# An attention and FFN block rebuilt: masked heads as 32-row fp32 scores instead of stacked split operands

## The chip, the cores and the metric

The kernel runs on one core of one Trainium2 chip. The metric is device time in microseconds. Before the change it is 88.12 us (median of 3 runs, 87.96 to 88.37).

## The reference, cut to what matters

The input x has 4 images of 128 channels and 16 x 16 = 256 positions (tokens), all in fp32. The block computes

```python
x = x + conv(ln_c(x))                # ln_c: over channels, eps 1e-6
# conv: t = layernorm over channels (eps 1e-5) * gamma + beta; t = t @ Wqkv.T + bqkv
#       8 heads of 16: S = Q K.T / 4; A = softmax(S); O = A V; O @ Wproj.T + bproj
t = tokens(x)
t = t + ffn(ln_t(t))                 # ln_t: over channels, eps 1e-5
# ffn: y = t @ w_lora.T; y @ W.T ; w_lora[o, j*16+k] = NF4[qidx[o, j*16+k]] * scales[o*8+j]
```

so per image 8 heads of a 256 x 256 score matrix with a row softmax, 32 heads in all, between two pairs of norms.

## The kernel before

The program is written engine by engine, with semaphores, and each engine's queue runs in the order of its code.

**Front.** Each image is transposed on PE (`x_turn`), its statistics are taken token by token on VectorE (`stats`, `normalize`), and it is transposed back and scaled (`t_turn`, `affine`). `project` (L639) makes K and Q. To get fp32 accuracy out of fp32r products, K and Q are split into a high and a low half (`split_hi`, L337 and L338; `split_lo`, L475), and 16 DMAs of 256 KB (`stack`, L240) lay four combinations of the halves (hi hi, hi lo, lo hi, lo lo) one below the other in `stk`, 16 rows per term and head. Rows 64 and 65 are for the maxima, the rest is filled with zeros or ones by GpSimd, ScalarE and VectorE.

**Scores.** A loop over steps `s` treats one head per step. `max_scores` (L674) computes queries x keys; VectorE takes the row maxima (`maxima`, L486). After four heads the negated maxima, split in two halves (L493, L495), are transposed on PE, copied by ScalarE (L407) and laid into `stk` by a DMA on SP's queue (L247). 11 steps (`LAG`) after its maxima, the same head's product is computed again as keys x queries, now with the maximum subtracted by the two extra rows (`exp_scores`, L725), and ScalarE takes the exponentials (L415). Group by group (4 heads) `values` (L738) multiplies with V and a column of ones, in four column groups of the array.

**Tail.** Per image the outputs are transposed on PE, divided by the sums (L569, L571), transposed again, projected and added to x (L799, L801), normalized token by token (L454 to L462), transposed (L616) and multiplied by the FFN's weight (L774, L775); SP stores the result (L219, L257). The FFN's two weights are multiplied once (`w2_t`, L765), after GpSimd has dequantized one: 16 selections (L291), a tree of four sums (L295) and a scaling (L298), which come behind GpSimd's fills (L271). The step `W2_STEP` is 23.

**Queues.** SP issues the loads in order (x image 0, Wqkv, x images 1 to 3, biases, Wproj, W, qidx, scales), then the stacks of images 0 to 2, then the groups' rows of maxima with the last image's stacks between them, then the stores. PE's clock is kept up in places by transposes of the identity (`keep_warm`).

Of the kernel before, what the change touches and what calls it, by code (L numbers as in the profile page):

```python
# [5 lines left out]
ALU = mybir.AluOpType  # L6
ACT = mybir.ActivationFunctionType
AX_X = mybir.AxisListType.X
F32 = mybir.dt.float32
F32R = mybir.dt.float32r  # L10
# [12 lines left out]
def metaformer_kernel(nc, x, gamma, beta, wqkv, bqkv, wproj, bproj, qidx, scales, wffn, out):  # L23
# [5 lines left out]

    B, C, HH, WW = x.shape
    T = HH * WW
    NH = 8
# [3 lines left out]
    TERMS = 4  # L42
    SROWS = TERMS * D
    MROWS = 2
    GH = 4
    NG = NH // GH
    NGRP = B * NG
    NB = B * NH
    NM, NX = 3, 2
    EARLY = 2  # L50
    LAG = 11
    TURN_MAX = 7
    DVE_FROM = NB
    BANKS = NX + NM
    NE = 12
    assert C == P and NT == 2 and D == 16 and T == 256
# [5 lines left out]
    with ExitStack() as ctx:  # L62
# [11 lines left out]
        xb = sb("xb", [P, B, T])  # L74
        ident = sb("ident", [P, P])
        gcol, bcol, bpcol = sb("gcol", [P, 1]), sb("bcol", [P, 1]), sb("bpcol", [P, 1])
        bvcol = sb("bvcol", [P, 1])
        bpv = sb("bpv", [P, 1])
        bqk = sb("bqk", [P, 2])
        wqkv_n = sb("wqkv_n", [P, 3, C])  # L80
        wproj_n, wffn_n = sb("wproj_n", [P, C]), sb("wffn_n", [P, C])
        wqk_t = sb("wqk_t", [P, 2, D, NH])
        wv_t = sb("wv_t", [P, NH, D])
        wx_t = sb("wx_t", [P, 2, C])
        wproj_t, wffn_t = wx_t[:, 0, :], wx_t[:, 1, :]
        qidx_i, qidx_f = sb("qidx_i", [P, C], I32), sb("qidx_f", [P, C])
        scale_s = sb("scale_s", [P, C // NF4_BLOCK])
        pick = sb("pick", [P, len(NF4), C])
        lora_s = sb("lora_s", [P, C // NF4_BLOCK, NF4_BLOCK])
        w2_t = sb("w2_t", [P, C])  # L90
        eps1, eps2 = sb("eps1", [P, 1]), sb("eps2", [P, 1])
        const = sb("const", [P, 2])
        st6 = sb("st6", [P, 2, B, NT, 6])
        mv = sb("mv", [P, 2, B, NT, 2])
        lnv = sb("lnv", [P, 2, B, NT])
        rstd = sb("rstd", [P, 2, B, NT])
        tn = sb("tn", [P, B, NT, C])
        tc = sb("tc", [P, B, T])
        KHI, KLO, QHI, QLO = range(4)
        hl = sb("hl", [P, B, 4, T], F32R)  # L100
        K, Q = 0, 1
        stk = sb("stk", [P, B, NH, 2, T], F32R)
        vp = sb("vp", [P, B, NT, NH, 32])
        mx = sb("mx", [P, 2, NT, GH])
        nm = sb("nm", [P, 2, NT, MROWS, GH], F32R)
        mt = sb("mt", [MROWS * GH, 2, T], F32R)
        ex = sb("ex", [P, NE, NT, T])
        os_ = sb("os_", [P, 2, NG, T])
        rden = sb("rden", [P, 2, NT, NH])
        on = sb("on", [P, 2, NT, NH, D])  # L110
        ot = sb("ot", [P, 2, T])
        t2n = sb("t2n", [P, 2, NT, C])
        t2c = sb("t2c", [P, 2, T])
        res = sb("res", [P, B, T])


        SE = pb("SE", [P, NX, NT * T])
        SM = pb("SM", [P, NM, NT * T])
        OB = pb("OB", [P, NG, T])
        TA = pb("TA", [P, 512])  # L120
        TB = pb("TB", [P, 512])

        def front(b):

            return (SE[:, 0, :], SE[:, 1, :], OB[:, :, :].rearrange("p g q -> p (g q)"), TA[:, :])[b]

        def qk_bank(b):

            return SM[:, b, :] if b < NM else TB[:, :]

        LAST_O, LAST_X1 = (TA[:, :], SM[:, 0, :]), (SM[:, 1, :], SM[:, 2, :])
        LAST_T2, LAST_F = (SE[:, 0, :], SE[:, 1, :]), (TB[:, :], OB[:, :, :].rearrange("p g q -> p (g q)"))

        def exp_bank(v):

            first = NB - LAG + 2
            if v < first:
                return SE[:, v % NX, :], (v - NX if v >= NX else None)  # L140
            i = (v - first) % BANKS
            before = v - BANKS if v - BANKS >= first else None
            if i < NM:
                return SM[:, i, :], before
            e = i - NM
            if before is None:
                before = max(w for w in range(first) if w % NX == e)
            return SE[:, e, :], before


        x_in = [sem(f"x_in{b}") for b in range(B)]
        wqkv_in, affine_in, bqk_in, bv_in = sem("wqkv_in"), sem("affine_in"), sem("bqk_in"), sem("bv_in")
        wproj_in, wffn_in, nf4_in, bproj_in = sem("wproj_in"), sem("wffn_in"), sem("nf4_in"), sem("bproj_in")
        ident_zero, ident_ok, eps_ok = sem("ident_zero"), sem("ident_ok"), sem("eps_ok")
        fill_act, const_ok = sem("fill_act"), sem("const_ok")
        fill_dve, fill_pool, pe_bpv, bpv_ok = sem("fill_dve"), sem("fill_pool"), sem("pe_bpv"), sem("bpv_ok")
        vones_ok, xb_ok = sem("vones_ok"), sem("xb_ok")
        nf4_step, lora_ok = sem("nf4_step"), sem("lora_ok")
        pe_w, w_ok, pe_w2, w2_ok, pe_wx, wx_ok = (sem(n) for n in ("pe_w", "w_ok", "pe_w2", "w2_ok", "pe_wx", "wx_ok"))
        pe_xt, bn1, mv1, ln1, r1, tn_ok = (sem(n) for n in ("pe_xt", "bn1", "mv1", "ln1", "r1", "tn_ok"))  # L160
        pe_tc, tc_ok, pe_qk, hi_ok, lo_ok = (sem(n) for n in ("pe_tc", "tc_ok", "pe_qk", "hi_ok", "lo_ok"))
        pe_v, v_ok = sem("pe_v"), sem("v_ok")
        stk_in = [sem(f"stk_in{b}") for b in range(B)]
        pe_max, max_ok, nmh_ok, nml_ok = sem("pe_max"), sem("max_ok"), sem("nmh_ok"), sem("nml_ok")
        pe_mt, mt_ok = sem("pe_mt"), sem("mt_ok")
        m_in = [sem("m_in0"), sem("m_in1")]
        pe_s, ex_ok, pe_av, os_ok = sem("pe_s"), sem("ex_ok"), sem("pe_av"), sem("os_ok")
        pe_on, rden_ok, on_ok, pe_ot, ot_ok = (sem(n) for n in ("pe_on", "rden_ok", "on_ok", "pe_ot", "ot_ok"))
        pe_x1, bn2, mv2, ln2, r2, t2n_ok = (sem(n) for n in ("pe_x1", "bn2", "mv2", "ln2", "r2", "t2n_ok"))
        pe_t2, t2c_ok, pe_f, res_ok = (sem(n) for n in ("pe_t2", "t2c_ok", "pe_f", "res_ok"))  # L170
        stored = sem("stored")

        (last_on, last_rden, last_norm, last_ot, last_otc, last_x1, last_bn, last_mv, last_ln, last_r, last_t2n,
         last_t2, last_t2c, last_f, last_res) = (sem("last_" + n) for n in (
             "on", "rden", "norm", "ot", "otc", "x1", "bn", "mv", "ln", "r", "t2n", "t2", "t2c", "f", "res"))


        def max_head(s):
            return s if s < NB else None

        def exp_head(s):
            return s - LAG if 0 <= s - LAG < NB else None

        def group(s, first):
            g, r = divmod(s - first, GH)
            return g if r == 0 and 0 <= g < NGRP else None

        def mt_group(s):

            return group(s, TURN_MAX)  # L190

        def nm_group(v):

            return group(v, GH)

        def av_group(s):

            return group(s, LAG + GH + 1)


        ON, OT, X1, NORM2, T2, FFN = 1, 3, 5, 6, 8, 10

        def tail(s, at):

            b, r = divmod(s - at - (LAG + NH + 1), NH)
            return b if r == 0 and 0 <= b < B - 1 else None

        LAST = NB + LAG + 1
        STEPS = LAST - NH + FFN + 1
        L = B - 1  # L210
        W2_STEP = LAG + NH + 4

        block = ctx.enter_context(nc.Block())
# [654 lines left out]
```

## Time and profile before

| | |
|---|---|
| time, median of 3 runs | 88.12 us |
| the profiled execution, first to last instruction | 86.5 us |
| PE busy | 61.8 us (71%), 439 products |
| VectorE busy | 48.0 us (56%) |
| ScalarE busy | 41.5 us (48%) |
| GpSimd busy | 27.8 us (32%) |
| moved by DMA | 5.78 MB, of these 0.92 MB read from and 0.52 MB written to HBM |

The profile has one span for the execution, and the runs are timed around it: their median is 1.6 us longer. A full fp32 product shows up as two records of its line (two passes), an fp32r product or an fp32 transpose as one. Passes overlap in the array, so the durations of PE's records are longer than the distance from one start to the next; the distances are what counts. The granted clock is shown as full before its first entry at 10.8 us.

### The profile page before, as it was taken

To read this page: it belongs to the slowest core of one execution; us is meant where nothing else is said; L and a number is where in the kernel's file an instruction comes from. 1 tells how busy PE (TensorE), PEld (TensorE's weight loads), DVE (VectorE), ACT (ScalarE), POOL (GpSimd) and SP (SyncE) were. 2 spreads that over 40 slices of the span, in tenths; PEclk is the share of its full clock that TensorE was granted. 3 is DMA by queue.
4 is the path that set the end of the run, shared out by engine and by line. 5 is a ranking of instruction groups with operands and counts; after the bars stand their busy time and mean duration, and the time that the engine had idled before them with its cause. 6 is when DMAs were issued, how large, how long until landed. Compare 5 with 4: busy or idle time off the path is not lost.

```text
span 86.5 us, 1317 instructions
## 1 busy us (share of the span) xinstructions
PE 61.8 (71%) x439; PEld 49.1 (57%) x439; DVE 48.0 (56%) x134; ACT 41.5 (48%) x94; POOL 27.8 (32%) x36
## 2 busy tenths in 40 slices
PE   3998997700299409300793969899999989959970
PEld 3886776500399209200783656669675868627940
DVE  4599464400099926600183666869896577377550
ACT  6835299520035360100273666676958687440430
POOL 6999998988899810000000000000000000000000
PEclk9999999998555975555569999999999999999998
DMA  0941009999999999999999600000000100100102
GB/s 19 272 93 44 0 4 170 111 114 114 120 110 117 114 113 120 111 115 116 115 113 114 68 8 4 0 4 8 4 0 26 38 4 8 61 0 0 61 0 61
DMA packets 6837, 5.78 MB, mean 67 GB/s; under 512 B 1264, under 2 KB 6320, under 8 KB 6832
## 3 DMA queue, kind: packets, MB, share of 16 engines
q1 hardware_dynamic: 6480, 5.71, 52.1%
q8 instruction: 3, 0.05, 0.3%
q10 hardware_dynamic: 288, 0.00, 0.2%
q14 instruction: 2, 0.02, 0.1%
q0 software_dynamic: 64, 0.00, 0.1%
HBM read 0.92 MB, written 0.52 MB: 17 GB/s over the span
## 4 chain that ended last, share of the span: by engine, by line
PE 52%; DMA 19%; issue 10%; DVE 10%; ACT 5%; POOL 1%; POOLq 0%; ACTq 0%
DMA stk<-mt 19%; PE SE L725 8%; PE SM L674 7%; PE OB L738 6%; PE TA L616 6%; PE SM L639 4%; PE SE L616 3%; PE SM L616 3%; PE TB L616 3%; DVE mx L486 2%; PE TB L774 2%; DVE t2n L462 2%; PE TB L801 2%; PE TB L775 1%; ACT ex L415 1%
## 5 line engine op out<-in xcount | busy, mean ns | idle before, releaser
L486 DVE TENSOR_REDUCE mx<-SM 128x2 f32<-128x512 f32 x32 | 21.3, 687 | 22.0 <-PE SM L674 21.7
L674 PE MATMUL SM<-stk 128*128 128x256 f32 x64 | 17.4, 377 | 8.7 <-issue 8.7
L415 ACT ACTIVATE ex<-SE 128x512 f32<-128x512 f32 x26 | 15.0, 594 | 14.0 <-PE SE L725 13.5
L674 PEld LDWEIGHTS SM<-stk 128*128 128x128 f32 x64 | 12.7, 247 | 10.5 <-issue 9.0
L725 PE MATMUL SE<-stk 128*128 128x256 f32 x52 | 12.0, 316 | 8.3 <-DMA stk<-mt 8.3
L725 PEld LDWEIGHTS SE<-stk 128*128 128x128 f32 x52 | 8.8, 210 | 9.3 <-issue 8.0
L291 POOL TENSOR_SCALAR pick<-qidx_f 128x128 f32<-128x128 f32 x16 | 10.2, 642 | 1.2
L271 POOL MEMSET stk<- 64x2048 f32 x5 | 9.0, 1800 | 0.3
L738 PE MATMUL OB<-ex,vp 128*32 128x256 f32 x128 | 8.6, 385 | 0.7 <-ACT ex L415 0.7
L407 ACT ACTIVATE mt<-TA 8x256 fp32r<-8x256 f32 x8 | 2.9, 364 | 6.4 <-PE TA L616 6.4
L616 PE MATMUL SE<-ident 128*128 128x128 f32 x21 | 5.4, 330 | 0.0
L738 PEld LDWEIGHTS OB<-ex,vp 128*32 128x32 f32 x128 | 3.3, 109 | 3.3 <-ACT ex L415 1.1
L295 POOL TENSOR_TENSOR pick<-pick 128x1024 f32<-128x1024 f32 (+3 forms) x4 | 4.8, 1212 | 0.3
L639 PE MATMUL SM<-tc,wqk_t 128*128 128x256 f32 x12 | 4.8, 486 | 0.0
L616 PE MATMUL SM<-ident 128*128 128x128 f32 x13 | 3.5, 425 | 1.5 <-POOL ident L264 1.5
L475 DVE SCALAR_TENSOR_TENSOR hl<-SM,bqk,hl 128x256 fp32r<-128x256 f32 x6 | 2.6, 480 | 3.3 <-ACT hl L338 3.3
L415 ACT ACTIVATE ex<-SM 128x512 f32<-128x512 f32 x6 | 3.3, 588 | 1.6 <-PE SM L725 1.6
L616 PE MATMUL TA<-ident,nm 128*8 128x128 f32 x16 | 3.4, 295 | 1.0 <-DVE nm L495 0.5
L344 ACT ACTIVATE vp<-TA 128x256 f32<-128x256 f32 x1 | 0.4, 383 | 7.5 <-PE TA L648 7.5
L311 ACT ACTIVATE stk<-const 64x2048 fp32r<-64x2048 f32 x2 | 3.8, 1906 | 0.0
L616 PEld LDWEIGHTS SM<-ident 128*128 128x128 f32 x13 | 2.7, 226 | 1.5 <-POOL ident L264 1.5
L616 PEld LDWEIGHTS SE<-ident 128*128 128x128 f32 x21 | 3.2, 163 | 0.0
(137 smaller groups left out, 104.3 us busy)
## 6 DMA issues: line engine op xcount, KB each, us to landing
stk<-hl SPq DMA_DIRECT2D x16, 256.0 KB, 13.6
xs<-in_x_dram SPq DMA_DIRECT2D x4, 128.0 KB, 2.7
out_dram<-res SPq DMA_DIRECT2D x3, 128.0 KB, 1.7
wqkv_n<-in_L_conv_Wqkv_dram SPq DMA_DIRECT2D x1, 192.0 KB, 2.9
stk<-mt SPq DMA_DIRECT2D x8, 8.0 KB
out_dram<-res SPq DMA_DIRECT2D x2, 64.0 KB, 1.6
wproj_n<-in_L_conv_Wproj_dram SPq DMA_DIRECT2D x1, 64.0 KB, 2.3
wffn_n<-in_L_ffn_W_dram SPq DMA_DIRECT2D x1, 64.0 KB, 2.3
```

The lines of the kernel that those rows point to most:

```text
L271: pool.memset(stk[SROWS:P, b, :, part, :].bitcast(F32), value).then_inc(fill_pool, 1)
L291: pool.tensor_scalar(pick[:, k, :], qidx_f[:, :], float(k), value, ALU.is_equal, ALU.mult).then_inc(nf4_step, 1)
L295: pool.tensor_tensor(pick[:, 0:half, :], pick[:, 0:half, :], pick[:, half:2 * half, :], ALU.add).then_inc(nf4_step, 1)
L311: act.activation(stk[SROWS:P, b, :, part, :], const[SROWS:P, which:which + 1].unsqueeze(2).to_broadcast([P - SROWS, NH, T]), ACT.Copy).the ...
L407: act.activation(mt[:, g % 2, :], TA[0:MROWS * GH, 0:T], ACT.Copy).then_inc(mt_ok, 1)
L415: act.activation(ex[:, v % NE, :, :].rearrange("p t q -> p (t q)"), exp_bank(v)[0], ACT.Exp, scale=float(D) ** -0.5).then_inc(ex_ok, 1)
L486: dve.tensor_reduce(mx[:, g % 2, :, v % GH], SM[:, v % NM, :].rearrange("p (t k) -> p t k", t=NT), AX_X, ALU.max).then_inc(max_ok, 1)
L616: return pe.transpose(dst, src, ident[:, :])
L639: last = pe.matmul(qk_bank(b)[:, i * T:(i + 1) * T], wqk_t[:, part, :, :].rearrange("c d h -> c (d h)"), tc[:, b, :], start=True, stop=True)
L674: last = pe.matmul(SM[:, v % NM, t * T:(t + 1) * T], stk[:, b, h, Q, t * P:(t + 1) * P], stk[:, b, h, K, :], start=True, stop=True)
L725: last = pe.matmul(bank[:, t * T:(t + 1) * T], stk[:, b, h, K, t * P:(t + 1) * P], stk[:, b, h, Q, :], start=True, stop=True)
L738: last = pe.matmul(OB[32 * i:32 * i + 32, gi, :], vp[:, b, t, GH * gi + i, :], ex[:, (GH * g + i) % NE, t, :], start=(t == 0), stop=(t == ...
```

## The change

The kernel is written anew. What stays is the order of the loads' kind, the dequantization on GpSimd, the steps with lagging exponentials and the multiplication with V in column groups.

- *Channel-major norms.* Nothing is transposed any more. With `cmat` = identity - 1/128 a product centres all tokens of an image over the channels (`centre`), ScalarE squares it, a product with `jmat` = 1/128 gives the variance in every row (`variance`), ScalarE takes logarithm and exponential, VectorE scales (`norm1`). The second norm does the same (`xc2`, `sq2`, `y`), with `cmat` folded into the FFN's weight (`w2c_t`).
- *Masked heads.* K and Q keep their 128 channels. For each parity `e` of the heads `K1[:, b, e]` and `Q2[:, b, e]` keep 16 of each 32 rows and have zeros in the others, except one row: 1 in K1, and in Q2 the row of negated maxima, brought by four DMAs per group (one per head). So a head's product is an fp32 product over 32 rows, in one of four row groups, and the bias is added by the mask. ScalarE and VectorE mask image 0, GpSimd (`mask`) images 1 to 3: four operations per image, of 128 x 256, with a scale and a bias column.
- *Steps.* A step treats a unit of two heads (16 units; heads of row groups 0 and 1, or 2 and 3). `scores(s)` issues the four products of unit `s` for the maxima first, then the four products of the unit of step `s - LAG` (LAG = 4), in the other two row groups, for the exponentials. Three banks for maxima, two for exponentials. VectorE transposes a group's maxima by 32 x 32 blocks.
- *Tail.* The attention output is block-transposed on VectorE, divided on GpSimd (VectorE for the last image), transposed back (`ot`), and then projected, centred and multiplied in the steps `x1_of`, `xc2_of` and `y_of`, one step apart. PE has no `keep_warm` after the start.
- *GpSimd's order.* Six selections; at step 2 the masks of image 1 and then the other ten selections, the tree and the scaling; at step 6 the masks of image 2; at step 10 those of image 3.
- *PE's waits.* Step 7 waits for the dequantized weight, step 8 for the masks of image 2.

The diff replaces most lines; these are the ones that the prediction speaks of:

```diff
+            def mask(b):
+                pool.wait_ge(kq_ok, b)
+                pool.wait_ge(kqb_ok, 2)
+                for e in range(2):
+                    pool.tensor_scalar(K1[:, b, e, :], kq[:, b % 2, 0, :], keep2[:, e:e + 1], kb2[:, e:e + 1],
+                                       ALU.mult, ALU.add).then_inc(k1_ok, 1)
+                    pool.tensor_scalar(Q2[:, b, e, :], kq[:, b % 2, 1, :], keep2[:, e:e + 1], qb2[:, e:e + 1],
+                                       ALU.mult, ALU.add).then_inc(q2_ok, 1)
+            picks(0, 6)
+            for s in range(END + 1):
+                b = qk_of(s - 1)
+                if b is not None:
+                    mask(b)
+                if s == 2:
+                    picks(6, len(NF4))
...
+            for g in range(NGRP):
+                b, e = divmod(g, 2)
+                sp.wait_ge(mxt_ok, g + 1)
+                row = 16 * (1 - e)
+                for i in range(NR):
+                    sp.dma_start(Q2[32 * i + row:32 * i + row + 1, b, e, :], mxt[i::16, g % 2, :]).then_inc(m_in[g % 2], 16)
...
+            def scores(s):
+                u, v = (s if s < NU else None), exp_unit(s)
+                if u is not None:
+                    g = group_of(u)
+                    b, e = divmod(g, 2)
+                    n = 2 * u
+                    if u % 2 == 0:
+                        pe.wait_ge(k1_ok, g + 1)
+                        pe.wait_ge(q2_ok, g + 1)
+                    if n + 1 >= NM:
+                        pe.wait_ge(max_ok, n + 2 - NM)
...
+                if u is not None:
+                    for t in range(NT):
+                        for k, i in enumerate(row_groups(u)):
+                            r = slice(32 * i, 32 * i + 32)
+                            last = pe.matmul(M[:, (n + k) % NM, t * T:(t + 1) * T], Q2[r, b, e, t * P:(t + 1) * P],
+                                             K1[r, b, e, :], start=True, stop=True)
...
+                if v is not None:
+                    if (s - LAG) % 2 == 0:
+                        pe.wait_ge(m_in[gv % 2], 64 * (gv // 2 + 1))
+                    for t in range(NT):
+                        for k, i in enumerate(row_groups(v)):
+                            if w >= NX and t == 0:
+                                pe.wait_ge(ex_ok, w + 1 + k - NX)
+                            r = slice(32 * i, 32 * i + 32)
+                            last = pe.matmul(E[:, (w + k) % NX, t * T:(t + 1) * T], K1[r, bv, ev, t * P:(t + 1) * P],
+                                             Q2[r, bv, ev, :], start=True, stop=True)
...
+            for s in range(END + 1):
+                if s < STEPS:
+                    scores(s)
...
+                if s == BPV_STEP:
+                    pe.wait_ge(wx_ok, 1)
+                    pe.wait_ge(b3_ok, 1)
+                    pe.matmul(OB[:, 0, 0:1], wproj_t, b3[:, 2:3], start=True, stop=True).then_inc(pe_bpv, 1)
+                if s == W2_STEP:
+                    pe.wait_ge(lora_ok, 1)
...
+                b = qk_of(s)
+                if b is not None:
+                    pe.wait_ge(xn_ok, b + 1)
+                    project(XA[:, 0, :], b, 1).then_inc(pe_k, 1)
+                    project(XA[:, 1, :], b, 0).then_inc(pe_q, 1)
+                g = av_of(s)
+                if g is not None:
+                    attend(g)
+                b = x1_of(s)
+                if b is not None:
+                    pe.wait_ge(ot_ok, b + 1)
```

In these lines W2_STEP is 7, image b's projections (`qk_of`) stand in step 4b - 3, `attend` of group g in step 2g + 6, `x1_of` of image b in step 4b + 9.

## Rows read from the trace of the kernel before

**Rows 1.** The page's 40 slices: busy tenths, granted clock, DMA share.

```profile
PE   3998997700299409300793969899999989959970
...
PEclk9999999998555975555569999999999999999998
DMA  0941009999999999999999600000000100100102
```

**Rows 2.** The chain that ended last: start us, us, what.

```profile
9.85 0.85 PE SM L639 x2
...
11.27 0.43 PE SM L639 x2
...
17.06 6.09 issue
...
29.81 11.74 DMA stk<-mt
...
56.44 0.24 PE SM L674 x2
...
84.19 0.29 DVE res L602
```

**Rows 3.** Windows: length, each engine's busy us (instructions), clock, DMA share, GB/s.

```profile
17.00:23.20 6.20, 0.11 (x2) 0.08 (x1) 0.00 (x0) 0.77 (x3) 5.51 (x9) 0.83 1.13 114
23.20:41.70 18.50, 9.11 (x44) 8.23 (x44) 9.51 (x18) 4.63 (x8) 6.79 (x8) 0.59 1.12 115
41.70:46.00 4.30, 3.81 (x18) 3.47 (x18) 2.69 (x6) 2.64 (x5) 0.00 (x0) 0.62 1.09 115
46.00:70.00 24.00, 21.96 (x214) 16.57 (x214) 16.59 (x46) 16.20 (x37) 0.00 (x0) 1.00 0.16 22
```

**Rows 4.** GpSimd's timeline: start us, us, engine, line, operation, shapes, count.

```profile
13.55 11.34 POOL L291 TENSOR_SCALAR pick<-qidx_f 128x128 f32<-128x128 f32 x16
24.98 5.08 POOL L295 TENSOR_TENSOR pick<-pick 128x1024 f32<-128x1024 f32 x4
...
28.79 0.75 POOL L295 TENSOR_TENSOR pick<-pick 128x256 f32<-128x256 f32 x1
...
30.14 0.40 POOL L298 TENSOR_TENSOR lora_s<-pick,scale_s 128x128 f32<-128x128 f32 x1
```

**Rows 5.** The timelines of PE and ScalarE around two hand-overs, one after another.

```profile
15.52 1.10 PE L639 MATMUL TB<-tc,wqk_t 128*128 128x256 f32 x4 [0.90 <-ACT bpv L363]
...
16.66 0.47 ACT L337 ACTIVATE hl<-TB,bqk 128x256 fp32r<-128x256 f32 x1 [1.01 <-PE TB L639]
...
47.72 1.07 PE L738 MATMUL OB<-ex,vp 128*32 128x256 f32 x16
48.72 0.39 PE L674 MATMUL SM<-stk 128*128 128x256 f32 x1
```

**Rows 6.** Groups by line: shapes, count, busy us, mean ns, idle before.

```profile
L486 DVE TENSOR_REDUCE mx<-SM 128x2 f32<-128x512 f32 x32 | 21.3, 687 | 22.0 <-PE SM L674 21.7
L415 ACT ACTIVATE ex<-SE 128x512 f32<-128x512 f32 x26 | 15.0, 594 | 14.0 <-PE SE L725 13.5
...
L475 DVE SCALAR_TENSOR_TENSOR hl<-SM,bqk,hl 128x256 fp32r<-128x256 f32 x6 | 2.6, 480 | 3.3 <-ACT hl L338 3.3
...
L526 DVE COPY os_<-OB 128x256 f32<-128x256 f32 x4 | 1.7, 424 | 1.7 <-PE OB L738 1.7
...
L337 ACT ACTIVATE hl<-SM,bqk 128x256 fp32r<-128x256 f32 x3 | 1.4, 471 | 0.3 <-PE SM L639 0.3
...
L569 DVE RECIPROCAL rden<-TA 128x16 f32<-128x16 f32 x3 | 0.8, 255 | 0.3 <-PE TA L616 0.3
```

**Rows 7.** PE's timeline at the start.

```profile
1.51 2.18 PE L616 MATMUL SM<-ident 128*128 128x128 f32 x9 [1.51 <-POOL ident L264]
```

**Rows 8.** SP's timeline: one issue of a group's row of maxima.

```profile
61.20 0.61 SPq L247 DMA_DIRECT2D stk<-mt  x1
```

**Rows 9.** DMA issues: count, size, median us from issue to landing.

```profile
out_dram<-res SPq DMA_DIRECT2D x3, 128.0 KB, 1.7
```

More of the change, by code:

```diff
@@ new lines, in metaformer_kernel, with group_of, row_groups, exp_unit @@
+        STEPS = NU + LAG
+        def group_of(unit):
+            return unit // 2
+        def row_groups(unit):
+            return (2 * (unit % 2), 2 * (unit % 2) + 1)
+        def exp_unit(s):
+            v = s - LAG
+            return v ^ 1 if 0 <= v < NU else None
+        def slot(g, i):
+            return 4 * g + 2 * ((i // 2) ^ 1) + i % 2
+        def at(s, first, every, count):
+            k, r = divmod(s - first, every)
+            return k if r == 0 and 0 <= k < count else None
@@ L223, in _ @@
             sp.dma_start(xs[:, 1, :], x_v[1]).then_inc(x_in[1], 16)
-            sp.dma_start(xs[:, 2, :], x_v[2]).then_inc(x_in[2], 16)
-            sp.dma_start(xs[:, 3, :], x_v[3]).then_inc(x_in[3], 16)
-            with nc.allow_non_contiguous_dma(reason="small vectors, one element per partition"):
-                for part in (1, 0):
-                    sp.dma_start(bqk[:, part:part + 1], bqkv.rearrange("(h p d a) -> p d h a", h=NH, p=3, a=1)[part]).then_inc(bqk_in, 16)
             sp.dma_start(wproj_n[:, :], wproj).then_inc(wproj_in, 16)
@@ L605, in _ @@
+                if s < NU:
+                    maximum(2 * s)
+                    maximum(2 * s + 1)
+                    if s % 2:
+                        turn_maxima(s // 2)
         @block.tensor
         def _(pe):
[L607 to L613 removed]
             def turn(dst, src):
                 return pe.transpose(dst, src, ident[:, :])
[L618 to L622 removed]
@@ L673, in max_scores, with variance, project, values @@
+            def variance(b):
+                pe.wait_ge(sq1_ok, b + 1)
+                if b == 0:
+                    pe.wait_ge(jmat_ok, 1)
+                pe.matmul(XA[:, 1, :], jmat[:, :], sq1[:, b % 2, :], start=True, stop=True).then_inc(pe_var, 1)
+            def project(dst, b, part):
+                return pe.matmul(dst, w3_t[:, part, :, :].rearrange("c h d -> c (h d)"), xn[:, b, :], start=True, stop=True)
+            def values(b, bank):
                 for t in range(NT):
-                    last = pe.matmul(SM[:, v % NM, t * T:(t + 1) * T], stk[:, b, h, Q, t * P:(t + 1) * P],
-                                     stk[:, b, h, K, :], start=True, stop=True)
@@ L676, in max_scores @@
-                last.then_inc(pe_max, 1)
+                    last = pe.matmul(bank[:, t * C:(t + 1) * C], xn[:, b, t * P:(t + 1) * P],
+                                     w3_t[:, 2, :, :].rearrange("c h d -> c (h d)"), start=True, stop=True)
+                last.then_inc(pe_v, 1)
             pe.wait_ge(ident_ok, 1)
-            keep_warm(9, SM[:, 2, 0:P])
-            x_turn(0)
+            keep_warm(10, M[:, 0, 0:P])
+            centre(0)
             pe.wait_ge(wqkv_in, 16)
-            take(TB, w_ok, 2)
@@ L785, in _ @@
[L785 to L792 removed]
+                    variance(b)
+                b = qk_of(s)
+                if b is not None:
+                    pe.wait_ge(xn_ok, b + 1)
+                    project(XA[:, 0, :], b, 1).then_inc(pe_k, 1)
+                    project(XA[:, 1, :], b, 0).then_inc(pe_q, 1)
```

915 lines of the change are left out of this document (329 added, 586 removed).

## The prediction

> **What bounds the kernel now.** The page's slices come first [rows 1]. PE does nothing in slices 9, 10, 15, 18 and 19, all but the first of them with the DMA share at 9, and its clock is near half in 11 to 13 and 16 to 20. The chain that ended last names the cause [rows 2]: 6.09 us before the first maxima product, in which the operand stacks are copied, and 11.74 us in which the first group's row of maxima waits behind the remaining copies. The first exponential product starts only at 41.7 us. The windows [rows 3] show 24.7 of 86.5 us spent so: in 17.0 to 23.2 us PE works 0.11 us, in 23.2 to 41.7 us 9.1 of 18.5 us. From 46 us on the kernel is bound by PE: 21.96 busy of 24.00 us. So two things can be won: the wait for the copies in front, and PE's time behind. Third, GpSimd [rows 4]: its dequantization (16 selections, a tree of sums, one scaling) ends at 30.5 us, and today nobody waits for it. The change makes somebody wait.
>
> Prices used throughout. A full fp32 product with 256 columns is two passes: 0.43 us at the high clock, 0.85 at the low one [rows 2]. From the start of a product of 4 passes to the reader's start are 1.14 us (15.52 to 16.66, [rows 5]), 0.85 of it passes, so 0.29 is latency; after another engine PE starts some 0.11 later. A maximum takes 0.69 and an exponential 0.59 [rows 6].
>
> **The change, part by part.**
>
> *Removed.* 16 copies of 256 KB and their two waits; the hi and lo halves, the fills, the transposes of x, of the maxima and of the output. Exponentials can start about 20 us sooner.
>
> *Score products.* Today a head's products are two fp32r products per direction: 0.24 us per pair at the high clock [rows 2]. Now they are plain fp32 on 32 rows, so two passes of 0.213 each; four products of a unit (two heads, two halves) are eight passes, which is 1.71 us one after another and 0.86 if two row groups work side by side. Rows for row groups don't exist. The nearest is the attention product, four column groups: 16 passes stand in 1.00 us (47.72 to 48.72, [rows 5]), against 3.4 one after another. So groups of the array do work side by side; I take 0.86 for a unit, bounds 0.86 and 1.71. The exponentials' unit is always in the two row groups that the maxima's unit of its step leaves free, so I also let both run at once: 0.86 per step; bounds 0.86 and 1.73.
>
> *Start.* Ten warming transposes at the low clock end at 3.9 us (nine take 2.18, [rows 7]). Then, at the low clock: centre 0.85+0.29, square 0.38, variance 0.11+0.85+0.29, logarithm 0.47 (as an activation with a bias column, [rows 6]) and exponential 0.39 with 0.1 between, scaling 0.48 after a wait of 0.4 for the bias columns: 8.5. K, Q, the next image's centre and the values follow on PE, 0.11+0.85+0.85+0.85+0.65 (clock rising as it did near 11 us): the first maxima product at 11.9 us, where 23.15 is now.
>
> *Steps 0 to 7.* A step cannot be shorter than product 0.86, latency 0.29, the first maximum 0.69 and 0.11: 1.95 us, since the next unit needs that maximum's bank. In between PE does the next image's work, 5 products of 0.43 per four steps or 0.53 per step: 2.48. Steps 0 and 1 also wait for the weight copy and the bias sum on VectorE, 0.5 each. The eighth unit starts at 11.9 + 7 x 2.48 + 0.8 = 30.1 (0.8 of the two waits is not covered), and PE could go on at 32.5.
>
> *GpSimd's queue.* This is the step that decides. The masks of image 1 need its K and Q copy: first maxima 12.8 to 15.1, bias sum 16.0, scaling 16.6, projections 17.8, copy 0.6: 18.4. GpSimd has done 6 selections by then and sits idle. It then does 4 masks, the other 10 selections at 0.71 (16 in 11.34), the tree 5.08, the scaling 0.40 [rows 4], and only then the masks of image 2, two of which step 8 needs. A mask is one input, two operations, 256 columns; no row has it. From below: 0.75, a sum of 256 columns. From above: twice a selection, 1.4. I take 1.08, midway; below the sum I see no reason to go, since the sum has one operation and the mask two. Sum: 18.4 + 4 x 1.08 + 7.1 + 5.1 + 0.5 + 2 x 1.08 = 37.6. PE waits for the dequantized weight at step 7 anyway (35.4) and for the masks until 37.7; it could have gone on at 32.5. So 5.2 us of stall, bounds 3.2 and 7.1 (six masks at 0.75 or 1.4).
>
> *Clock.* PE idled from 17.1 us and was at half at 21; after a second long idle it was half again, and 3.3 us of dense products passed before it rose [rows 1 to 3]. A stall of 5 to 7 us has the same length: two steps then run products at twice the time, about 2.2 us in all. Bounds 0 and 4.
>
> *Steps 8 to 19.* Per image, four steps of both units: PE has 4 x 0.86 scores, two attention products of 1.0 with 0.1 of change on each side, 5 x 0.43 of norms and projections, 4 x 0.43 of tail: 9.7 us. To that comes a chain for which PE, in order, stands still once per image: attention done, VectorE's block transpose 0.69 (as a reduce of 512 columns), reciprocal 0.26, GpSimd's normalization 0.75, transpose back 0.42 (as a copy of 256), together 2.1 with the hand-overs, of which I estimate 1.2 uncovered, since the step's scores (0.86) were issued ahead of it. 10.9 us per four steps, so 2.7 a step; now PE's 24.00 us from 46 us on hold some 5.5 groups of four heads [rows 3], so 8.7 for eight heads, and the new steady state is the slower of the two. From step 8 (37.7) to the last exponentials' product (step 19) are 11 steps: 37.7 + 11 x 2.73 = 67.8. The rows of maxima go through four small DMAs per group: 0.61 for an issue [rows 8], about 3.4 until the last one lands (three issues ahead of it, and then the 1.7 of a store, [rows 9]); they have some 4 us. At nothing, then; if a landing takes 1 us more, up to 6 us in all.
>
> *Tail.* From the last product: 0.86+0.29, two exponentials 1.15, attention 0.11+1.1+0.29, block transpose 0.69, reciprocal 0.26, normalization on VectorE 0.43, transpose 0.42, projection 0.83, residual 0.48, centre 0.83, square 0.38, output and variance 1.25, logarithm and exponential 0.86, two products 0.84, hand-overs 0.5: 11.6. The store adds 2.0 as it does now (84.5 to 86.5, [rows 2]). 67.8 + 11.6 + 2.0 = 81.4.
>
> Sum: 81.4 + 2.2 of clock = 83.6 us of span against 86.5. The runs' median lies 1.6 above the profiled span, so 85.2; I say **85.0 us**.
>
> **A rule beside the rows.** The 16 passes in 1.00 us show products of different groups overtaking a product's own second pass. The Trainium skill, "TensorE: Matmul & The Clock Gate", Part 3 (The mechanism), says that products start and end strictly in program order. By that rule the exponentials' unit would queue behind the maxima's and the time would be rival one's.
> Selections of 128 columns take 0.64 us on GpSimd. The Trainium skill, "GPSIMD Engine Reference", section 4.1 (Engine selection), puts operations with one input at about VectorE's rate; by that a mask would be near 0.45 us and the time rival four's. The selections speak against it.
>
> **Rivals.**
> 1. *Products stay in order.* The maxima's unit then holds back the exponentials' unit by three of its four passes, so a step's PE work is 1.5 rather than 0.86. For: no row shows one product overtaking one ahead of it in the queue. Against: the attention products [rows 5]. Over the twelve steps with both, part hidden by waits, 2.8 us: 88.0. Chance 0.15.
> 2. *Slower: row groups don't work side by side.* Place: every score unit. Price: 1.71 instead of 0.86, both units in sequence, 3.4 us a step where both run; steps of 1.71+0.29+0.69+0.11 = 2.8, with PE's other work 3.2, before, and 5.0 (3.2 once the maxima are done) behind: 11.9 + 8 x 3.2 + 8 x 5.0 + 4 x 3.2 + 13.6 + 1.6 = 105. It decides early: a unit of 1.0 us is enough to use up the 3 us of gain. For: no row shows row groups. Against: column groups do. Chance 0.08.
> 3. *The clock stays low over long stretches.* At half speed PE's 9.7 us per four steps become 19.4, 4.85 a step, so 11 x (4.85 - 2.73) = 23 more from step 8 on: 108; half of that stretch, 96. For: the clock has fallen twice here during thin work. Against: in 46 to 70 us it stays full, and the new steady state keeps PE busy 9.7 of 10.9 us. Chance 0.12.
> 4. *Masks cost little.* At 0.45 us each the masks of image 2 are done at 33.8, 3.8 sooner, and the clock may not fall: 79 to 82. Against: [rows 4]. Chance 0.10.
>
> **Chances.** Forecast 0.50: 81.5 to 88.5, by the bounds of the masks (2 either way) and of the clock; nearly all faster. With 0.05 for what I don't see (slower): faster by over 0.5%, which is about what a measurement of this kernel can tell from no change, 0.42 + 0.06 + 0.10 = 0.58; same 0.05 + 0.04 = 0.09; slower 0.03 + 0.05 + 0.08 + 0.12 + 0.05 = 0.33. Left out of 79 to 94: rival 2, most of rival 3, a little of rival 4, together under 0.2.
>
> **What would show it.** First maxima product near 12 us, first exponentials' product near 22 (four steps and the DMAs). Score units with starts of their passes in pairs 0.21 us apart, both units of a step overlapping. GpSimd without a gap from 18 to 38 us, PE idle from about 32 to 38 with the releaser GpSimd, then a stretch of low clock. Steps of 2.7 us afterwards, PE waiting once per image for the transposed output. I am wrong if masks take under 0.6 or over 1.5 us, if units take over 1.0 us, or if the granted clock is below full outside the stall.

## The result and the profile after

The changed kernel takes 80.7 us (median of 4 runs, 79.38 to 82.26) against 88.04 for the kernel before beside it. The ratio is 0.907, 95% interval 0.895 to 0.920. The profiled execution took 79.53 us, its span is 77.7. A ratio takes only the executions within 1.5% of the fastest of their kernel (here 79.38 and 79.53 us), a median takes all. Forecast were 85.0 us and a span of 83.6.

The page of the kernel after: span, busy time of each engine, and the slices that answer to [rows 1].

```profile
span 77.7 us, 1362 instructions
...
PE 63.7 (82%) x497; PEld 39.9 (51%) x497; DVE 36.9 (48%) x85; ACT 32.6 (42%) x66; POOL 28.7 (37%) x48
...
PE   2997996699999899999899997699993999237900
...
PEclk9999999855555999999999999999999999995555
DMA  0853000000000000000000000001002000010002
```

PE, busy 61.8 us before, is busy 63.7: the time that PE is busy does not fall, the empty slices go. What is low now is the clock, once in slices 8 to 13 and once in the last four. The windows of the same kernel cut the span there (length, busy us and instructions of PE, PEld, VectorE, ScalarE, GpSimd, clock, DMA share, GB/s):

```profile
15.10:25.30 10.20, 10.20 (x45) 5.61 (x44) 4.54 (x9) 2.35 (x5) 7.96 (x13) 0.50 0.01 2
25.30:32.70 7.40, 7.08 (x77) 4.52 (x76) 4.24 (x9) 4.87 (x11) 6.97 (x9) 1.00 0.01 1
32.70:63.15 30.45, 27.50 (x281) 16.83 (x281) 18.37 (x39) 16.62 (x34) 6.54 (x11) 1.00 0.04 11
...
69.70:77.70 8.00, 3.29 (x6) 1.67 (x6) 1.03 (x3) 1.27 (x3) 0.00 (x0) 0.50 0.05 16
```

GpSimd's timeline of the kernel after, which answers to [rows 4] (start us, us, engine, line, operation, shapes, count, idle before):

```profile
16.57 0.56 POOL L215 TENSOR_SCALAR K<-kq,keep,kb 128x256 f32<-128x256 f32 x1 [5.98 <-ACT kq L275]
...
18.83 7.14 POOL L209 TENSOR_SCALAR pick<-qidx_f 128x128 f32<-128x128 f32 x10
26.05 5.04 POOL L230 TENSOR_TENSOR pick<-pick 128x1024 f32<-128x1024 f32 x4
31.17 0.40 POOL L233 TENSOR_TENSOR lora_s<-pick,scale_s 128x128 f32<-128x128 f32 x1
31.56 0.56 POOL L215 TENSOR_SCALAR K<-kq,keep,kb 128x256 f32<-128x256 f32 x1
32.10 0.56 POOL L217 TENSOR_SCALAR Q<-kq,keep,qb 128x256 f32<-128x256 f32 x1
```

The order is the forecast one: six selections, a wait for image 1's K and Q, four masks, ten selections, the tree, the scaling, the masks of image 2. But a mask takes 0.56 us, and the two that step 8 needs are done at 32.66 us.

The chain of the kernel after (start us, us, what), at the start with the first maxima product, around step 8, and in the tail; it answers to [rows 2]:

```profile
3.91 0.87 PE XA L467 x2
...
5.24 0.70 PE XA L473 x2
...
8.46 0.43 PE XB L476 x2
...
9.76 1.06 PE M L528 x8
...
31.82 0.42 PE XB L576 x2
32.24 0.43 PE XA L467 x2
32.68 0.09 issue
32.76 0.48 PE M L528 x2
...
69.94 1.23 PE XB L603 x2
...
71.63 1.22 PE XB L611 x2
72.85 0.87 PE XB L612 x2
...
75.15 0.43 DVE res L443
```

The two passes of a product take 0.87 us at 3.9 us and 0.43 at 8.5, so the clock has risen in between; the trace's first entry of the granted clock is at 4.84. The wait before the first maxima product is gone: 9.76 us in place of the 23.15 in which the 6.09 us wait of [rows 2] ended. Step 8 starts at 32.76 us, 0.1 after its masks; but PE came from its own work of step 7 (L576, L467) only at 32.68. So PE did not stand still there. In the tail a product of 0.70 us at the high clock (the same form at 49.10 in a run below) takes 1.22.

PE's timeline of the kernel after in step 6. Each line (x2) is one pass of each of two products, which stand in two different row groups. Of the four lines of L528 the first two are the two passes of its first two products and the last two those of the other two; L540 likewise:

```profile
27.93 0.48 PE L528 MATMUL M<-K,Q 32*128 32x256 f32 x2
27.96 0.48 PE L540 MATMUL E<-Q,K 32*128 32x256 f32 x2
28.25 0.38 PE L528 MATMUL M<-K,Q 32*128 32x256 f32 x2
28.28 0.38 PE L540 MATMUL E<-Q,K 32*128 32x256 f32 x2
28.47 0.38 PE L528 MATMUL M<-K,Q 32*128 32x256 f32 x2
28.50 0.38 PE L540 MATMUL E<-Q,K 32*128 32x256 f32 x2
28.68 0.38 PE L528 MATMUL M<-K,Q 32*128 32x256 f32 x2
28.71 0.38 PE L540 MATMUL E<-Q,K 32*128 32x256 f32 x2
```

The sixteen passes of both units are through, and the next product starts, 1.09 us after the first (29.02). That is far from the 3.4 of one after another, and 0.23 above the 0.86 that the prediction took: the first two lines of L528 stand 0.32 apart, the others 0.21 to 0.22. Both units of a step thus run side by side, in four row groups, although the code issues all four products for the maxima (L528) ahead of those for the exponentials (L540): the first two of L540 start at 27.96, the last two of L528 at 28.47.

Where the gain comes from: the first exponential product starts at 22.11 us in place of 41.7, which is 19.6 us. What follows it takes 77.7 - 22.1 = 55.6 us in place of 86.5 - 41.7 = 44.8, which gives 10.8 back. Together 8.8, the difference of the spans.

### The profile page after: what moved, and what is told of

Same layout as the page of the kernel before. It is cut to its first block, busy times and chain, and to the rows that moved or that the text cites. A ratio compares the mean times of both kernels' runs of the same rounds, so it can differ in the third digit from the quotient of the medians.

```text
span 77.7 us, 1362 instructions
## 1 busy us (share of the span) xinstructions
PE 63.7 (82%) x497; PEld 39.9 (51%) x497; DVE 36.9 (48%) x85; ACT 32.6 (42%) x66; POOL 28.7 (37%) x48
## 4 chain that ended last, share of the span: by engine, by line
PE 67%; DVE 15%; ACT 8%; issue 5%; POOL 2%; POOLq 0%; DVEq 0%
PE M L528 19%; PE OB L556 8%; PE E L540 8%; PE XA L476 5%; PE XB L603 4%; PE XA L467 4%; DVE zz L388 4%; PE M L453 3%; PE XB L599 3%; ACT ex L321 3%; PE XA L480 3%; DVE mx L373 3%; PE XB L611 2%; DVE xn L345 2%; DVE ot L397 2%
## 5 line engine op out<-in xcount | busy, mean ns | idle before, releaser
L373 DVE TENSOR_REDUCE mx<-M 128x2 f32<-128x512 f32 x32 | 20.5, 683 | 12.1 <-PE M L528 12.0
L321 ACT ACTIVATE ex<-E 128x512 f32<-128x512 f32 x32 | 17.4, 594 | 15.4 <-PE E L540 15.3
L528 PE MATMUL M<-K,Q 32*128 32x256 f32 x128 | 21.0, 450 | 0.8 <-DVE mx L373 0.7
L540 PE MATMUL E<-Q,K 32*128 32x256 f32 x128 | 19.9, 416 | 0.0
L528 PEld LDWEIGHTS M<-K,Q 32*128 32x128 f32 x128 | 12.6, 209 | 7.1 <-issue 4.1
L540 PEld LDWEIGHTS E<-Q,K 32*128 32x128 f32 x128 | 12.5, 192 | 1.7 <-issue 1.0
L215 POOL TENSOR_SCALAR K<-kq,keep,kb 128x256 f32<-128x256 f32 x6 | 3.4, 558 | 7.5 <-ACT kq L275 7.5
L476 PE MATMUL XA<-xn,w_t 128*128 128x256 f32 x12 | 3.7, 434 | 1.3 <-DVE xn L345 1.3
L453 PE MATMUL M<-ident 128*128 128x128 f32 x16 | 3.4, 371 | 1.5 <-POOL ident L197 1.5
L603 PE MATMUL XB<-x,cmat 128*128 128x256 f32 x8 | 3.3, 501 | 0.6 <-DVE x L431 0.6
```

Source lines behind the costliest of these rows:

```text
L321: act.activation(ex[:, w % NE, :, :].rearrange("p t q -> p (t q)"), E[:, w % NX, :], ACT.Exp, scale=float(D) ** -0.5).then_inc(ex_ok, 1)
L373: dve.tensor_reduce(mx[:, g % 2, :].rearrange("p (t i) -> p i t", t=NT)[:, i], M[:, n % NM, :].rearrange("p (t k) -> p t k", t=NT), AX_X, ...
L453: return pe.transpose(dst, src, ident[:, :])
L476: return pe.matmul(dst, w3_t[:, part, :, :].rearrange("c h d -> c (h d)"), xn[:, b, :], start=True, stop=True)
L528: last = pe.matmul(M[:, (n + k) % NM, t * T:(t + 1) * T], Q2[r, b, e, t * P:(t + 1) * P], K1[r, b, e, :], start=True, stop=True)
L540: last = pe.matmul(E[:, (w + k) % NX, t * T:(t + 1) * T], K1[r, bv, ev, t * P:(t + 1) * P], Q2[r, bv, ev, :], start=True, stop=True)
```

## The experiments

Two theories stood after the result. (In the texts put down ahead of each run, A is the theory held for that run, B and C are its rivals.) **A:** GpSimd's queue and PE's own work end together near step 8 (32.66 and 32.68 us). The low clock from 15.1 to 25.3 us is paid inside GpSimd's queue, so taking away one of the two bounds gives nothing. **B:** the stall for GpSimd followed by a low clock, as in the prediction, is the mechanism, and only the mask's price kept it away.

**GpSimd's queue shortened.**

```diff
-            picks(0, 6)
+            picks(0, len(NF4))
...
-                if s == 2:
-                    picks(6, len(NF4))
```

> All 16 selections stand ahead of the first masks, in the time in which GpSimd idles from 10.6 to 16.6 us, so the masks of image 2 are ready some 7 us sooner than at 33. Theory A (two bounds meet at step 8: GpSimd at 32.7 us and PE, slowed by the low clock of steps 1 to 4, at 32.7 us too): the first unit of step 8 still starts near 32 us and the time falls by 0 to 0.6 us. Rival B (the prediction's: GpSimd's queue alone decides when step 8 starts): step 8 starts 2 to 3 us sooner and the time falls as much, to about 77.

Measured: 80.09 us (79.14 to 83.84), ratio 0.909 (95% interval 0.899 to 0.918), profiled span 77.9. The ten selections now fill the 6 us in which GpSimd waited, and the masks of image 2 begin at 28.85 us instead of 31.56; the two that step 8 needs are done at 29.95. Still step 8 starts at 32.77, right behind PE's own work:

```profile
32.19 0.60 PE L466 MATMUL XA<-xs,cmat 128*128 128x256 f32 x2
32.77 0.48 PE L527 MATMUL M<-K,Q 32*128 32x256 f32 x2
```

PE is the bound there too, with its clock at half from 14.5 to 24.8 us. The two lowest executions (79.14, 79.75) are where those of the kernel after are (79.38, 79.53). As far as it goes, A holds.

**GpSimd's queue lengthened.** Each mask is computed twice, the first time into a tile that nobody reads.

```diff
                 for e in range(2):
+                    pool.tensor_scalar(again[:, b, e, 0, :], kq[:, b % 2, 0, :], keep2[:, e:e + 1], kb2[:, e:e + 1],
+                                       ALU.mult, ALU.add)
                     pool.tensor_scalar(K1[:, b, e, :], ...
+                    pool.tensor_scalar(again[:, b, e, 1, :], kq[:, b % 2, 1, :], keep2[:, e:e + 1], qb2[:, e:e + 1],
+                                       ALU.mult, ALU.add)
                     pool.tensor_scalar(Q2[:, b, e, :], ...
```

> Each GpSimd mask is computed twice (the second copy into an unused tile), so a mask costs 1.1 us instead of 0.56, the price that the prediction took. Theory A: six more operations of 0.55 ahead of step 8 put its start from 32.8 to 36.1 us and the time up by 3.3 us, to about 82.8, with no loss of clock. Rival B (a stall of that length also drops the clock, as the prediction had it): 5 us and more, about 85. Rival C (GpSimd's queue isn't what step 8 waits for): under 1 us.

Measured: 86.97 us (84.66 to 89.63), ratio 0.969 (0.961 to 0.978). A mask costs 1.1 us here, about what the prediction took for one (1.08). PE's timeline of this kernel, with the start of steps 8 and 9, and one of its windows:

```profile
33.77 0.49 PE L581 MATMUL XB<-wx_t,lora_s 128*128 128x128 f32 x2 [1.97 <-POOL lora_s L238]
...
35.98 0.80 PE L533 MATMUL M<-K,Q 32*128 32x256 f32 x2 [1.29 <-issue]
...
41.58 0.80 PE L533 MATMUL M<-K,Q 32*128 32x256 f32 x2
```

```profile
36.00:42.40 6.40, 6.40 (x44) 3.77 (x48) 2.17 (x4) 1.98 (x4) 2.04 (x4) 0.50 0.01 3
```

Now the forecast stall is there: 1.97 us for the dequantized weight and 1.29 for the masks. Behind it the clock falls to half and step 9 starts at 41.58, where the kernel after has 35.99: 5.6 us later, 3.2 of them from the later step 8 and 2.4 from the clock. The two lowest executions (84.66, 84.78) agree: they are 5.3 above those of the kernel after. So the prediction's mechanism exists, and rival B of this expectation held. The price of the clock is the forecast one (2.4 against 2.2); the stall, 3.3 in all, is shorter than the forecast 5.2, since GpSimd's masks begin 1.85 us sooner than forecast (16.55 against 18.4). (This profiled execution, 89.17 us, also has the clock at half from 66.3 to 76.5 us. Whether the masks have a part in that is not shown, and its span of 87.4 is not used.)

**PE kept busier in steps 0 to 3.** Six products of `cmat` with the first image go into a bank that nobody reads at that time; they add to no result. The same holds for all products called `warm` below.

```diff
+            def warm(n, dst):
+                for _ in range(n):
+                    pe.matmul(dst, cmat[:, :], xs[:, 0, :], start=True, stop=True)
...
+                if s < LAG:
+                    pe.wait_ge(b3_ok, 1)
+                    warm(1 + s // 2, E[:, 1, 0:T])
```

> Six more full products into an unread bank in steps 0 to 3, where the clock now falls. Theory A (behind step 4 GpSimd's queue covers it): units of steps 2 to 4 take 0.9 instead of 2.0 us, yet step 8 starts only 0.4 us sooner (the projections of image 1 end sooner and with them GpSimd's first mask); the time falls by 0 to 0.6 us. Rival B (the low clock is lost time): 2.5 to 3 us less, about 76.8.

Measured: 81.98 us (80.87 to 83.2), ratio 0.926 (0.918 to 0.934); span 79.2, 1.5 above the kernel after. Neither theory had it slower. The clock now stays full from 6.5 to 33.8 us. Step 7 starts at 28.72, PE then waits for the weight of GpSimd, and step 8 starts at 33.06:

```profile
31.92 0.49 PE L583 MATMUL XB<-wx_t,lora_s 128*128 128x128 f32 x2 [2.04 <-POOL lora_s L233]
...
33.06 0.48 PE L532 MATMUL M<-K,Q 32*128 32x256 f32 x2 [0.22 <-issue]
```

Behind that wait the clock is at half until 37.2. So a faster PE in front of a fixed queue gained nothing: it turned hidden low clock into idle time and then into a low clock that nothing hides.

**Both together** (all selections first, and the products of the run above).

> Both edits together. Theory A (each bound hides the other): step 8 starts near 28.5 us, 4 us sooner, and the time falls by 3 to 4.5 us, to 75 to 76.5, much more than the sum of the two alone. Rival B: the sum of the two alone. Rival C (the maxima's small DMAs or VectorE become the bound between): less than 1.5 us.

Measured: 77.98 us (77.18 to 83.6 over five runs), ratio 0.888 (0.879 to 0.898). Between the lowest executions of each kernel it is some 2 us less than the kernel after, where the two edits alone gave about nothing and 1.5 us more, as two bounds that meet would have it. It is less than the expectation said (75 to 76.5), and step 8 starts at 31.06, not near 28.5. The profiled execution took 83.6 us, since its clock falls at 58.3 us and stays at half to the end; another one of 82.51 has no trace. The other three are 77.18 to 77.98.

**The two units of a step in the same row groups.** The computation stays complete; the exponentials' unit only comes in the order of the maxima's.

```diff
-            return v ^ 1 if 0 <= v < NU else None
+            return v if 0 <= v < NU else None
...
-            return 4 * g + 2 * ((i // 2) ^ 1) + i % 2
+            return 4 * g + i
```

> The exponentials' unit uses the same two row groups as the maxima's unit of its step, so it must stand behind it. Theory A (the overlap of the two units is real and PE sets the pace from step 8 on): each of the 12 steps with both takes up to 0.86 us more; PE's waits for the transposed output (once per image) and VectorE's maxima hide part: 3 to 7 us more, 83 to 87. Rival B (the pace is set by VectorE's and ScalarE's waits, and PE has room): under 1 us.

Measured: 95.9 us median, 87.0 to 114.05 over four runs, and 83 to 87 expected; the profiled execution is the 87.0, span 85.2. PE's timeline of it, step 12, and its windows from step 8 on:

```profile
49.10 0.70 PE L611 MATMUL XB<-x,w2c_t 128*128 128x256 f32 x2
...
50.16 1.13 PE L528 MATMUL M<-K,Q 32*128 32x256 f32 x8
51.13 1.03 PE L540 MATMUL E<-Q,K 32*128 32x256 f32 x8
```

```profile
32.90:39.70 6.80, 6.80 (x36) 4.13 (x34) 1.58 (x3) 2.00 (x5) 0.78 (x2) 0.50 0.02 4
39.70:70.60 30.90, 29.34 (x248) 19.28 (x244) 16.18 (x33) 14.22 (x28) 5.47 (x9) 1.00 0.03 10
```

The second unit now starts 0.97 us after the first. From step 8 to the last exponentials' unit it takes 37.9 us (32.71 to 70.61), 30.4 in the kernel after. Some 3.4 of the 7.5 us more are the window at half clock, whose 6.8 us of work would take half as long at full; the other 4.1 are the lost overlap, so 0.4 per step. The 92.94, 98.86 and 114.05 us of this kernel have no trace; that they are long by the clock is argued from their mean clocks, 0.83 down to 0.65.

**The exponentials' products issued ahead of the maxima's** (the two blocks of `scores` change places).

> Each step's products for the exponentials are issued ahead of those for the maxima. Theory A (the waits of the exponentials' unit are fulfilled when PE comes to it, and the array runs both units side by side in either order): within 0.5 us of the version with the maxima first. Rival B (the exponentials' unit waits for a bank of ScalarE or for a row of maxima, and the maxima's unit now stands behind that wait): 2 us and more on top.

Measured: 81.54 us median, 79.35 to 83.57; the profiled execution 79.35, span 77.5. Step 8 starts at 32.92 (32.76 in the kernel after), the last exponentials' unit at 63.13 (63.15). Which unit stands first in the queue makes no difference that these runs can tell.

**PE kept busier in the last image's tail.** Six of the extra products before the projection, one after it and one after the centring, of the last image only.

```diff
+                if b == L:
+                    pe.wait_ge(max_ok, 2 * NU)
+                    warm(6, M[:, 0, 0:T])
                 if b is not None:
                     pe.wait_ge(ot_ok, b + 1)
```

> Eight full products into unread banks in the last image's tail: six behind the last attention product, one behind the projection, one behind the centring. Theory A (the clock falls at 69.7 us because PE is thin after 64 us, and the last three full products pay for it): they take 0.43 instead of 0.86 each, the time falls by 0.8 to 1.6 us. Rival B (the added products stand in the way of the ones that count): no change or slower.

Measured: 78.41 us (78.14 to 80.89), ratio 0.899 (0.895 to 0.904); its three lowest executions (78.14 to 78.47) are 1.1 below the two of the kernel after. In its profiled execution (80.89) the clock is full to the end of the tail. The same execution shows the front without any experiment: there the early clock happened to stay up, step 7 starts at 27.86, and PE waits for GpSimd.

```profile
PE XB L580 <- POOL lora_s L233: 3.2, 1, 3.2
```

Step 8 follows at 33.84, and the clock is at half from 31.0 to 37.8. It is the stall of the prediction, in one execution of nearly the same kernel. That the 81.87 and 82.26 us of the kernel after are such executions is likely (their mean clock is higher, 0.905 against 0.883, at a longer time), but they have no trace. Six of the traced kernels have the same products in steps 0 to 3. In the four whose clock rose at 4.3 to 5.3 us it fell again at 14.5 to 15.5, in the two where it rose at 5.6 and 7.1 (both units in the same row groups, and this one) it stayed up to 32.9 and 31.0, about PE's wait for the weight. Why is not shown.

**All of it.** All selections first; one extra product in each of steps 0 to 3; two ahead of every wait for the transposed output, six for the last image; one after the last projection and one after the last centring.

```diff
                 if b is not None:
-                    pe.wait_ge(ot_ok, b + 1)
...
+                    warm((2, 2, 2, 6)[b], XB[:, 1, :])
+                    pe.wait_ge(ot_ok, b + 1)
```

> All selections ahead of the first masks, one warming product in each of steps 0 to 3, two while PE waits for the transposed output of images 0 to 2, and the warm tail. Theory A (PE is the bound once GpSimd's queue is short, and the clock stays up from step 1 to the end): step 8 starts near 29.5 us, 3 us sooner, the tail is 1.2 us shorter: 75 to 76. Rival B (the warming products lengthen steps as much as the clock gives back): 77.5 to 79.

Measured: **76.28 us** (76.19 to 76.36), ratio 0.876 (0.872 to 0.879), span 74.5. It is faster than both kernels, and its runs lie within 0.17 us where those of the kernel after spread over 2.9. Its slices, one of its waits and its window of steps 8 to 19:

```profile
PEclk9999999999999999999999999999999999999999
```

```profile
PE XB L606 <- DVE ot L396: 0.4, 2, 0.2
```

```profile
29.68:60.69 31.01, 30.25 (x293) 18.79 (x293) 18.53 (x39) 16.67 (x34) 5.48 (x9) 1.00 0.04 11
```

Step 8 starts at 29.68, 3.1 us earlier. The eleven steps behind take 31.0 us: the waits for the transposed output have become extra products, at no gain there but a clock that stays up.

**The same without the selections first.**

> The version with all warming products, but with the selections where the change has them (six ahead, ten behind the first masks). Theory A (with the clock up in steps 0 to 4 PE comes to step 8 near 29.7 us and then waits for GpSimd's masks until about 33, and that idle time drops the clock): step 8 starts near 33 us, the next one 5 us later instead of 3.3: 5 us slower than with the selections ahead, about 80 to 82. Rival B (the warming alone does it, GpSimd's order doesn't count): within 1 us of 76.3.

Measured: 80.69 us (80.11 to 80.77), ratio 0.925 (0.920 to 0.930), 4.4 above the run before. PE's timeline at step 8:

```profile
31.63 0.49 PE L583 MATMUL XB<-wx_t,lora_s 128*128 128x128 f32 x2 [2.88 <-POOL lora_s L233]
...
32.76 0.51 PE L532 MATMUL M<-K,Q 32*128 32x256 f32 x2 [0.21 <-issue]
...
37.39 0.48 PE L532 MATMUL M<-K,Q 32*128 32x256 f32 x2
```

Step 8 starts at 32.76 and step 9 at 37.39, against 29.68 and 33.01: 3.1 us of stall, and 1.3 for the clock, which is at half from 33.1 to 36.5 behind it. So the order of GpSimd's queue, worth nothing in the first experiment, is worth 4.4 us once the clock is up.

**All of it with the masks twice.**

> The version with all warming products and all selections ahead, each mask computed twice. Theory A (GpSimd now has some 4 us of slack ahead of step 8): doubling the masks, which put 3.2 us on the start of step 8 before, costs 0.3 to 1 us, 76.6 to 77.3. Rival B (every microsecond of GpSimd's queue still counts): 3 us and more, over 79.

Measured: 76.63 us (76.43 to 76.7), ratio 0.879 (0.876 to 0.883). Six masks more ahead of step 8, 3.3 us of GpSimd, cost 0.35 us; the same doubling cost 5.3 in the kernel after, where GpSimd's queue has no slack. With the selections first it has: in the run without the doubling the masks that step 8 needs are done at 26.85 us, 2.8 ahead of it.

**Selections first and one extra product per step 0 to 3, nothing later.**

> All selections ahead and one warming product in each of steps 0 to 3, nothing warmed behind. Theory A (the clock in steps 8 to 19 and in the tail is what the later warming products give): step 8 as early as with all of them, near 29.7 us; 1.2 us lost in the tail, and 1 to 3 us more where the clock falls while PE waits for a transposed output: 77.5 to 79.5. Rival B (the later warming products do nothing but lengthen): 76.3 or less.

Measured: 80.86 us (80.72 to 80.96, and one execution of 88.72 without a trace), ratio 0.928 (0.923 to 0.932). The expectation was too low by 1.4 at its upper end. Step 8 starts as early as in the best kernel (29.75), but PE waits for the transposed output 4.6 us in all, and the clock falls:

```profile
57.30:67.55 10.25, 10.25 (x51) 5.24 (x54) 0.58 (x2) 3.45 (x7) 0.00 (x0) 0.50 0.01 2
```

So the extra products behind step 8 are worth 4.6 us together against these executions. It is the price of that fall and no fixed one: the kernel after waits as long for the transposed output (4.7 us) and keeps its clock until 69.7, and three executions of the run with both edits, which has nothing extra behind step 8 either, take 77.18 to 77.98. What decides whether the clock falls there stays open, and which of the low stretches each product prevents was not tried one by one.

## Why the prediction missed

The direction and the place of the gain were right. Two terms of the sum were mis-sized, the mask's price and the start, and with them the stall and its clock term, which the sum counts, did not come; the time came out 4.3 us below. From span to span: 83.6 forecast, 77.7 measured, 5.9 less. All three signs that the prediction named for being wrong are there: masks under 0.6 us, units over 1.0 us, a clock below full outside the stall.

1. **The mask's price, the main miss.** "I take 1.08, midway" between 0.75 and 1.4; measured 0.56 (mean of six), below the lower bound. Six of them stand between image 1's K and Q and step 8: 6 x 0.52 = 3.1 us. The reason given for the lower bound ("the sum has one operation and the mask two") failed. That the sum is longer because it has two tensors as inputs and the mask one is likely, but no run tries it. The Trainium skill, "GPSIMD Engine Reference", section 4.1 (Engine selection), puts operations with one input at about VectorE's rate; the 0.45 us worked out from that was nearer than the bound from the rows, though the measured 0.56 decides. VectorE's own mask of image 0 takes 0.54 us. The selections, which "speak against it", were the wrong neighbour: 0.644 for half the columns, with one input too, but with a comparison in them.
2. **The start, 1.9 us too long.** The first maxima product was put at 11.9 us, measured 9.7, since the clock rose at 4.8 us and not near 11. GpSimd's masks began at 16.57 instead of 18.4. That the clock rises after the first full products is read from this trace and not tested, nor is the part of the ten transposes ahead of them; in the other traces after the change it rises at 4.3 to 7.1 us, and the first maxima product starts at 9.5 to 10.7. Together with the masks: step 8 at 37.7 - 3.1 - 1.85 = 32.75, measured 32.76.
3. **The stall of 5.2 us.** It did not come, though PE's arrival was forecast well (32.5, measured 32.68). That is luck, two errors that cancel: the start was 2.2 us earlier, and then the clock was at half from 15.1 to 25.3 us in steps 1 to 4, where the prediction had it full. The first exponentials' product at 22.11 us, "near 22", is the same luck: the four steps ahead of it take 3.1 us each, not 2.48. Without that low stretch the stall is there, 2.0 us in the run with busier steps 0 to 3 and 2.9 in the one without the selections first.
4. **The clock term of 2.2 us.** Tied to the stall, it fell with it; the masks computed twice brought both back, 3.3 and 2.4 us. As a price it was right there (1.3 to 1.5 in three other traces with a stall), but in the kernel after there was no stall to tie it to.
5. **Steps 8 to 19.** Forecast 30.1 us, measured 30.4 (32.76 to 63.15), 2.77 a step for 2.73. Two units side by side take 1.09 us instead of 0.86, 2.5 us more in eleven steps, and PE's other work was put too long by 1.7 of that: 27.5 us busy in the window, 26.7 forecast (9.7 per four steps). The uncovered wait, estimated at 1.2 us, is there, but not for the first image; PE's waits in this window:

```profile
PE XB L599 <- DVE ot L397: 2.5, 2, 1.3
```

   The maxima's DMAs cost nothing, as said. The new steady state is the slower one, as said: 5.5 us per four heads against 24.00 / 5.5 = 4.4.
6. **The tail.** Forecast 13.6 us, measured 14.55, since the clock is at half from 69.7 us on. The run with extra products in the tail gets 1.1 back. The prediction had not looked for a low clock there, though it named thin work where it had seen the clock fall.

The balance: -3.1 - 1.85 - 2.2 + 0.3 + 0.95 = -5.9. (One reading of the first paragraph is off, with no effect on the sum: all five slices that it names for PE's idleness have the DMA share at 9, the first too.)

**The rivals.** The first (products stay in order) fell: the exponentials' unit starts 0.03 us behind the maxima's. The Trainium skill, "TensorE: Matmul & The Clock Gate", Part 3 (The mechanism), has products start and end in program order; these rows show starts against it, 27.96 ahead of the 28.47 of products issued earlier. The run with both units in the same row groups shows a price of that kind, some 0.4 us per step, and lower mean clocks besides. The second (row groups not side by side) fell by the same rows. The third (low clock over long stretches) did not come in this kernel beyond 10.2 and 8.0 us, both in or next to thin steps; but it did elsewhere: in the profiled execution of the run with both edits the clock is at half from 58.3 us to the end. The fourth (masks cost little, 79 to 82 us, chance 0.10) is what happened, at 0.56 us and 80.7 us. It deserved more of the chance: the two ends of the mask's price were from two-input sums and from comparisons, and a one-input multiplication and addition was in no row.

## What to carry to other kernels

When two engines' queues end at the same point, price the change for each alone and for both: here one alone gained nothing, the other cost 1.5 us, and the pair gained some 2 us. A stall of a few microseconds on PE costs its length and, here, 1.3 to 2.4 us more by the clock that falls behind it, so work that is moved ahead of a fixed queue must be followed to what it will wait for. A row of another operation is no bound for an unknown one, neither from below nor from above: on GpSimd here a column of a selection takes 5.0 ns, of a sum of 256 columns 2.9, of the mask 2.2.

## What was not expected of the hardware

- Products of different row groups overtake each other in the queue: 16 passes of two units, issued one unit after the other, start in fours within 0.03 us, one in each row group.
- A mask of 256 columns with a multiplication and an addition by columns (0.56 us) is faster on GpSimd than a selection of 128 columns with a comparison and a multiplication. The groups by line of the kernel after (count, busy us, mean ns, idle before):

```profile
L209 POOL TENSOR_SCALAR pick<-qidx_f 128x128 f32<-128x128 f32 x16 | 10.3, 644 | 1.2
...
L215 POOL TENSOR_SCALAR K<-kq,keep,kb 128x256 f32<-128x256 f32 x6 | 3.4, 558 | 7.5 <-ACT kq L275 7.5
```

- The same program has executions from 79.4 to 82.3 us, and with the two units in the same row groups from 87 to 114; their mean clocks differ, and where the clock was low is seen only in the traced ones. Eighteen extra products that nobody needs, with GpSimd's selections first, took both the time and the spread down (76.28, spread 0.17): more work on PE, less time.
